# Projecting one batch ahead of the others, x plus positions without a DRAM copy, and scatters in smaller groups

**Profiler page.** How to read it: one execution, slowest core, us unless ns; L and a number is a source line. 1 busy time by engine, 2 the same in 40 slices (tenths; PEclk the granted TensorE clock), 3 DMA queues, 4 the chain that set the end, 5 groups by cost and what they waited for, 6 DMA issues and landing times.

```text
span 1035.7 us, 17544 instructions
## 1 busy us (share of the span) xinstructions
PE 879.2 (85%) x5433; PEld 291.8 (28%) x5433; DVE 741.6 (72%) x867; ACT 695.0 (67%) x1307; POOL 385.7 (37%) x509
## 2 busy tenths in 40 slices
PE   1647068999899999989999989899999999899960
PEld 1534001111123333323333323333333333222110
DVE  6622788899897778767777777777777787678125
ACT  2334101888687877887778867877788777887860
POOL 5223264384511334436232405263333344262310
PEclk9968555999899999999999989999999999999885
DMA  7754241012102231203131321212122311010197
GB/s 214 208 222 145 85 129 58 22 43 64 55 22 70 70 119 52 71 28 88 38 88 39 91 93 51 80 50 81 50 80 70 115 57 50 9 56 9 34 146 149
DMA packets 74181, 82.91 MB, mean 80 GB/s; under 512 B 12286, under 2 KB 57982, under 8 KB 73966
## 3 DMA queue, kind: packets, MB, share of 16 engines
q1 hardware_dynamic: 51768, 51.21, 16.8%
q0 software_dynamic: 16528, 28.08, 10.6%
q10 hardware_dynamic: 5798, 2.51, 0.9%
HBM read 49.71 MB, written 35.75 MB: 83 GB/s over the span
## 4 chain that ended last, share of the span: by engine, by line
PE 46%; issue 15%; DVE 7%; DMA 7%; POOL 6%; SPq 4%; ACT 4%; ACTq 0%; DVEq 0%; POOLq 0%
PE bank L827 16%; PE bank L873 16%; DVE row_max L1172 5%; PE bank L898 5%; PE bank L893 5%; DMA X<-y_rows 4%; PE bank L862 3%; ACT probs L1048 3%; POOL y_rows L1356 2%; DMA work<-attn_sums 1%; SPq L706 1%; SPq L717 1%; DMA attn_sums<-sums 1%; POOL XP L1376 1%; PE bank L888 1%
## 5 line engine op out<-in xcount | busy, mean ns | idle before, releaser
L1172 DVE TENSOR_REDUCE row_max<-bank 128x1 f32<-128x1024 f32 x512 | 615.0, 1220 | 172.8 <-PE bank L827 165.9
L1048 ACT ACTIVATE probs<-bank 128x512 f32<-128x512 f32 x1024 | 546.1, 600 | 111.2 <-PE bank L862 110.5
L827 PE MATMUL bank<-KS,QS 48*128 48x512 bf16 x1024 | 322.0, 403 | 34.2 <-DMA QS<-q_parts_rows 12.6
L862 PE MATMUL bank<-QS,KS 51*128 51x512 bf16 x1024 | 323.3, 391 | 11.0 <-ACT probs L1048 7.8
L873 PE MATMUL bank<-probs,VS 128*32 128x512 f32 x2048 | 279.4, 618 | 0.8 <-ACT probs L1048 0.7
L1316 POOL COPY VS<-V 128x32 f32<-128x32 f32 x128 | 24.2, 208 | 414.5 <-PE bank L873 414.2
L827 PEld LDWEIGHTS bank<-KS,QS 48*128 48x128 bf16 x1024 | 60.9, 95 | 375.5 <-issue 201.5
L893 PE MATMUL bank<-XT,WB 128*128 128x512 f32 x184 | 102.0, 636 | 0.0
L1356 POOL DMA_INDIRECT y_rows<-YR,XR x92 | 89.9, 978 | 27.4 <-issue 21.0
L898 PE MATMUL bank<-WB,HID 128*128 128x128 f32 x736 | 94.4, 281 | 0.0
L898 PEld LDWEIGHTS bank<-WB,HID 128*128 128x128 f32 x736 | 85.6, 191 | 19.5 <-issue 10.2
(11 more groups left out here) (197 smaller groups left out, 532.7 us busy)
## 6 DMA issues: line engine op xcount, KB each, us to landing
slot_rows<-fill SPq DMA_DIRECT2D x1, 5934.0 KB, 26.4
XR<-slot_rows SPq DMA_DIRECT2D x23, 258.0 KB, 4.7
attn_sums<-sums SPq DMA_DIRECT2D x128, 32.0 KB
X<-y_rows POOLq DMA_DIRECT2D x2, 2048.0 KB, 19.5
q_parts_rows<-parts SPq DMA_DIRECT2D x24, 128.0 KB, 3.4
k_parts_rows<-parts SPq DMA_DIRECT2D x12, 256.0 KB, 3.2
KS<-k_parts_rows SPq DMA_DIRECT2D x32, 96.0 KB
QS<-q_parts_rows SPq DMA_DIRECT2D x64, 48.0 KB
```

The costliest lines, as they stand in the source:

```text
L827: last = mm(bank[:, 2 * (i % 2) + c, :], QS[rows, q:q + P], KS[rows, k:k + CH], start=True, stop=True)
L862: mm(logits_bank(t, u, wide, ffn), KS[rows, k:k + P], QS[rows, q:q + CH], start=True, stop=True).then_inc(tile_ready, 1)
L1048: nc.scalar.activation(probs[:, t % 2, u, :], logits_bank(t, u, wide, has_ffn), ACT.Exp).then_inc(tile_out, 1)
L1172: v_.tensor_reduce(row_max[:, half, n:n + 1], two_banks(2 * (i % 2)), AX_X, ALU.max).then_inc(item_read, 1)
```

**Starting point.**

| | before |
|---|---|
| median of 3 runs | 1040.66 us |
| the profiled execution: time / span | 1037.54 / 1035.7 us |
| mean granted TensorE clock | 0.917 of full speed |
| PE / DVE / ACT / POOL busy | 879.2 / 741.6 / 695.0 / 385.7 us |
| DMA, mean over the span | 82.91 MB, 80 GB/s |

**Reference program.**

```python
def reference(x, ...):
    xn = _layernorm(x, axis=-1)
    return x + attn(xn, rby, Wq, bq, ...) + ffn(xn, gate_w, ...)

def attn(x, ...):
    x = x + _pos_encoding(S, d, yellow)[None, :, :]
    Q, K, V = (proj(Wq, bq), proj(Wk, bk), proj(Wv, bv))      # B, 16, S, 8
    logits = einsum('bhqd,bhkd->bhqk', Q, K) / scale * scale_matrix
    out = einsum('bhqk,bhkd->bhqd', softmax(logits), V) * (1.0 + yellow * eps_adaptive)
    x = x + out.transpose(0, 2, 1, 3).reshape(B, S, d) @ Wo.T + bo
    return (x - mean) / sqrt(var + eps_rby) * gamma_rby + ln_beta

def ffn(x, ...):
    probs = softmax(xt @ gate_w + gate_b)                     # 1024 * 4 tokens, 8 experts
    mask = one_hot(top_k(probs, 2)).sum(axis=1) > 0
    h1 = relu(einsum('th,ehf->etf', xt, w1) + b1[:, None, :])  # f = 512
    out_e = einsum('etf,efh->eth', h1, w2) + b2[:, None, :]
    return einsum('eth,te->th', out_e, mask)
```

**Patch.**

- The two blocks become one. Batch 0 is normalised, projected, split (now by DVE), stored and loaded ahead; batch 1's projection follows beside the routing; those of batches 2 and 3 are taken in pieces between the products of the leading maxima (`beside_maxima`).
- The turned x plus positions is the sum of the turned tokens and the turned positions; `xp_rows` and its loads go away. `add_bias` makes XP from the tokens kept in SBUF and the positions, to which the bias is added once.
- `fill`, the 5.9 MB that initialise the slots, shares its SBUF with the buffers of the windows and is stored early; the copies of the expert weights go later.
- The scatters come in groups of 4 ahead of the windows and 12 in windows 0 to 3, rather than 8 throughout. The expert blocks start at window 5 rather than 6.
- At the end the last split of maxima goes between the two accumulating transfers.

```diff
-        xp_rows = nc.dram_tensor("xp_rows", (B, S, D), F32, kind="Internal").ap()
...
-        FFN_FIRST = 6
+        FFN_FIRST = 5
...
+                    store_q(sp, 0)
+                    sp.wait_ge(q_stored, NC * PARTS_STORES)
+                    sp.wait_ge(k_stored, PARTS_STORES)
+                    load_unit(0, halves=(0,))
+                    load_unit(1)
+                    store_parts(1)
+                    load_max(0)
+                    store_parts(2)
...
+                    load_max(1)
+                    store_parts(3)
+                    load_unit(2)
+                    load_max(2)
+                    load_unit(3)
...
+                    def beside_maxima(i, v):
+                        n = (v * ITEMS + i - 3) // 2
+                        if i % 2 == 0 or not 0 <= n < 6 * len(LATE):
+                            return
+                        b, piece, c = LATE[n // 6], n % 6 // NC, n % NC
+                        if piece == 0:
+                            project_q(b, c)
+                        elif piece == 1:
+                            project_k(b, c)
+                        else:
+                            project_v(b, c)
...
                     for i in range(ITEMS):
                         max_item(i, 0, 0)
+                        beside_maxima(i, 0)
                     pe.wait_ge(ones_in, 2 * 16)
                     for v in range(1, LEAD):
                         for i in range(ITEMS):
                             max_item(i, v, v, turned=5)
                             if i == 3:
                                 turn_max(v - 1, 4)
+                            beside_maxima(i, v)
+                    pe.wait_ge(k_read, 2 * B - 1)
+                    pe.wait_ge(v_read, B)
...
+                    act.wait_ge(q_parts, 1)
+                    take_q(1)
+                    first_q(1)
...
+                    act.wait_ge(q_parts, 3)
+                    take_q(3)
+                    take_turned(0)
+                    first_q(3)
+                    act.wait_ge(k_parts, 3)
+                    take_k(3)
+                    first_k(3)
+                    second_q(3)
+                    second_k(3)
...
+                    normalise(0)
...
+                    split(0, q32, q_read, q_parts)
+                    split(1, k32, k_read, k_parts)
+                    take_v(0)
+                    normalise(3)
...
                     for i in range(ITEMS):
                         reduce_item(i, 0, 0)
                     negate(0, 0)
+                    take_v(2)
+                    for i in range(ITEMS):
+                        reduce_item(i, 1, 1)
+                        if i == ITEMS - 4:
+                            take_v(3)
+                    negate(1, 1)
...
                     def add_bias(b):
-                        pool.wait_ge(xp_in, (b + 1) * 16)
-                        tt(XP[:], XP[:], over_rows(bo_row), ALU.add).then_inc(xpb_ready, 1)
+                        if b:
+                            pool.wait_ge(y_ready, b)
+                        pool.wait_ge(bias_joined, 1)
+                        tt(XP[:], channels(b), pe_[:], ALU.add).then_inc(xpb_ready, 1)
...
+                    ROWS = (4, 4, 4, 4, 12, 12, 12, 12)
...
                     for t in range(STEPS):
                         stage_v(0, t)
-                    load_weights(0)
-                    place_rows(0, range(0, 2 * ROWS))
+                    split(1)
+                    pool.wait_ge(slots_ready, 1)
+                    pool.wait_ge(fill_stored, 16)
+                    rows_of(0)
+                    split(2)
+                    rows_of(1)
                     split_max(0)
-                    place_rows(0, range(2 * ROWS, 3 * ROWS))
+                    rows_of(2)
+                    split(3)
+                    rows_of(3)
...
-                    split_max(NW - 1)
 
                     add_bias(LAST)
...
                     for s in range(2):
+                        if s:
+                            split_max(NW - 1)
+                            pool.wait_ge(ffn_added, 16)
                         pool.dma_start(X[:], y_rows[s * B * S:(s + 1) * B * S].rearrange("(t p) d -> p t d", p=P),
                                        accum_op=ALU.add).then_inc(ffn_added, 16)
-                        pool.wait_ge(ffn_added, (s + 1) * 16)
```

More of the change, by code:

```diff
@@ new lines, in store_q, with store_k @@
+        def store_q(eng, b):
+            eng.wait_ge(q_parts, b + 1)
+            for n in range(PARTS):
+                for c in range(NC):
+                    eng.dma_start(q_parts_rows[b:b + 1, n, :, c].rearrange("o d h s -> h (o d) s"),
+                                  parts[:, 0, n, c * CH:(c + 1) * CH]).then_inc(q_stored, 16)
+        def store_k(eng, b):
+            eng.wait_ge(k_parts, b + 1)
+            for n in range(PARTS):
+                eng.dma_start(k_parts_rows[b:b + 1, n].rearrange("o d h s -> h (o d) s"),
+                              parts[:, 1, n, :]).then_inc(k_stored, 16)
@@ L666, in build, with xnT, xpT @@
             ids = XN[:, :, D].bitcast(U32)
-            flat = work[:].rearrange("p n s -> p (n s)")
+            wq, wk, wv = (sb(two, n, [P, D]) for n in ("wq", "wk", "wv"))
+            gw = sb(two, "gw", [P, E])
+            bv_row = sb(two, "bv_row", [P, D])
+            bqk = sb(two, "bqk", [P, 2])
+            rden = sb(two, "rden", [P, D // 2])
+            ang = sb(two, "ang", [P, NT, D // 2])
+            turns_ = sb(two, "turns_", [P, NT, D // 2])
+            half_sin = turns_
+            pe_ = sb(two, "pe_", [P, NT, D])
+            bn = sb(two, "bn", [P, TILES, 6])
+            mean_var = sb(two, "mean_var", [P, TILES, 2])
+            stat = sb(two, "stat", [P, 3, TILES])
+            FIRST, OTHERS = slice(0, NT), slice(NT, TILES)
+            var, std, rstd = (stat[:, i, :] for i in range(3))
+            b1_in = sb(two, "b1_in", [P, E, FT])
+            b2_in = sb(two, "b2_in", [P, E])
+            b2_rows = sb(two, "b2_rows", [E, D])
+            q32 = sb(two, "q32", [P, S])
+            k32 = sb(two, "k32", [P, S])
+            peT = work[:, 4, :]
+            def xnT(b):
+                return work[:, b, :]
+            def xpT(b):
+                return work[:, b if b else 1, :]
+            flat = shared
             def gate(n):
@@ L807, in _, with turn_tokens @@
                 def _(pe):
-                    mm = nc.tensor.matmul
+                    mm, turned = nc.tensor.matmul, nc.tensor.transpose
+                    def turn_tokens(b):
+                        if b == 1:
+                            pe.wait_ge(q_read, 1)
+                        if b == 2:
+                            pe.wait_ge(k_read, 1)
+                        if b == 3:
+                            pe.wait_ge(v_read, 1)
+                        pe.wait_ge(xn_ready[b], 1)
+                        to = two_banks(TURN_BANKS[b])
+                        for t in range(NT):
+                            last = turned(to[:, t * P:(t + 1) * P], XN[:, b * NT + t, 0:D], ident[:])
+                        last.then_inc(xn_turned, 1)
@@ new lines, in gate_logits, with project_q @@
+                    def gate_logits(b):
+                        pe.wait_ge(xnT_ready, b + 1)
+                        for t in range(NT):
+                            at = GATE_AT + (b * NT + t) * E
+                            last = mm(bank[:, 6, at:at + E], xnT(b)[:, t * P:(t + 1) * P], gw[:], start=True, stop=True)
+                        last.then_inc(gate_ready, 1)
+                    def project_q(b, c):
+                        if c == 0:
+                            pe.wait_ge(xpT_ready, b + 1)
+                            if b == 1:
+                                pe.wait_ge(xnT_ready, 2)
+                            if b >= 2:
+                                pe.wait_ge(q_read, 2 * b - 1)
+                            if b == 3:
+                                pe.wait_ge(k_read, 2 * b - 1)
+                        last = mm(bank[:, Q_BANKS[b] + c, :], wq[:], xpT(b)[:, c * CH:(c + 1) * CH], start=True, stop=True)
+                        if c == NC - 1:
+                            last.then_inc(q_ready, 1)
@@ new lines, in project_k @@
+                    def project_k(b, c):
+                        if c == 0:
+                            if b == 1:
+                                pe.wait_ge(xnT_ready, 3)
+                            if b == 2:
+                                pe.wait_ge(slots_ready, 1)
+                            if b == 3:
+                                pe.wait_ge(v_read, 3)
+                        last = mm(bank[:, K_BANKS[b] + c, :], wk[:], xpT(b)[:, c * CH:(c + 1) * CH], start=True, stop=True)
+                        if c == NC - 1:
+                            last.then_inc(k_ready, 1)
@@ new lines, in project_v @@
+                    def project_v(b, c):
+                        if c == 0:
+                            if b == 0:
```

(161 more changed lines are left out.)

499 lines of the change are left out of this document (176 added, 323 removed).

**Outcome.** Faster: a run takes 2.4% less time than it did.

The changed kernel takes 1016.99 us, the median of 4 runs (1014.09 to 1019.57), against 1041.58 us before in the same session (4 runs, 1040.23 to 1043.31). The ratio is 0.976, with a 95% interval of 0.9719 to 0.98: faster by 24.6 us, where 44 us were forecast. In the later session of the experiments two of the 13 runs of the kernel before took 1250 us at a granted clock of 0.64, and it is compared by its other 11, with a median of 1042.93 us (1038.12 to 1048.24).

What follows compares the result with a forecast made beforehand. In the front, DVE's reductions were taken to set the pace; the 32 windows, the larger part, to stay unchanged. 1040.7 - 36 (front) - 8 (end) = 997 us, range 983 to 1014, chance of faster 0.94.

Steps and rivals of the forecast that it cites:

- The main cause of the gain: Front: only batch 0's split and store stay ahead of the maxima; first window near 138 us rather than 174, 36 us less.
- two sizes: Front: reductions start near 94 us rather than 135; 39 us for 32 reductions, 2.5 for value evictions, 2 to 5 for waits.
- the 32 windows stay as they are: Windows, the larger part: unchanged; scatters only move and the expert blocks go one window earlier.
- The strongest way to the other side: First windows: GpSimd, with up to twelve scatters, hands maxima over late while TensorE's clock stays low; 1050 us; slower 0.04.
- The other half of it: First windows: TensorE's clock, 0.50 from 110 to 180 us, stays low, part of giving back all 44 us and more.
- The end: After the windows: bias joining skips an 8.24 us wait, adding transfers start some 14 us earlier, removing a 6.91 us wait; 8 us.
- the move of the last split behind the first transfer: End: joining the bias no longer stands behind the last split of maxima; counted within the 8 us.

**Why the prediction was right in direction and wrong in size.**

**The main cause of the gain was named.** It said that the first batch's maxima no longer wait for the other three, which starts window 0 at about 138 us rather than 174. Measured: 137.63 us, against 173.82. That the order does it was shown by putting only the order back: with all four batches projected and stored first, and everything else of the change kept (x plus positions without DRAM, one block, the tail), window 0 started at 170.60 us and the kernel took 1049.2 us instead of 1017.0. Of the 36.2 us, 33.0 are the order.

**Inside that term two sizes were off and cancelled.** The reductions were forecast to start at 94 us and to need 44 us until window 0. They started at 88.9 and needed 48.7, so that the 138 us came out as forecast partly by luck. The start was set by DVE, which was busy with the routing until 88.9 us; batch 0's parts, forecast for 60 us, were stored by 54.2 us. Of the 44 us, 39 were the 32 reductions. The 39 us were carried over from a stretch in which DVE set the pace. With a projection's piece put between two items, PE set it for most of the way: 41.05 us busy out of 48, at a granted clock of 0.61, with 2.00 us for a piece at 0.50 (1.2 GHz). In the 10 us before that, PE had been busy for only 2.07 us, at 0.50 too.

**The step that failed is that the 32 windows stay as they are, since the scatters only move.** The forecast gave the windows no loss, and none to the copies of the expert weights, which the change also moves. From window 0's sums to window 31's it took 801.3 us before and 820.9 us after. The main cause is the order of transfers on SyncE. Five of the seven copies, which before were all issued by 37.2 us, now stood behind unit 3's loads, among the windows, and were issued from 186.75 us on. There they stood ahead of the store of the sums and of the load of window 3's maxima, and made that store's issue take 13.43 us instead of 2.5. TensorE waited 16.7 us for maxima that had been split by 193.0 us and were needed at 203.6. Moving only the copies, back to the front into a gap where SyncE issued nothing (b2's behind the load of window 0's maxima), took the wait away and brought the kernel to 994.0 us, 23.0 us less than the change as it was, 18.4 of them at this one place by the profiled executions. That this is close to the 997 us predicted for the change is in part chance, since the end did not give what was forecast.

The Trainium skill bears on this. Its page "DMA: Bandwidth & Descriptors", section "Anatomy of one DMA — SWDGE (gpsimd) path", says that a semaphore wait happens on the issuing sequencer before dispatch, not in the DMA engines. The trace agrees: SyncE itself stood at loads of maxima for 53.3 us in four waits that ended between 116 and 240 us, the longest of 34.9 us, and all that follows in its order stood with it; this is how copies written ahead of the windows came to be issued at 186.75 us. The loss itself was no such wait: from 186.75 to 214.45 us SyncE was issuing transfers without a break. With the copies early it stood even longer at loads of maxima between the same times, 69.7 us in six waits, and TensorE did not wait at window 3.

**The strongest way to the other side had the right symptom and the wrong engine.** It said that GpSimd, with twelve scatters a window, hands the maxima over late. The maxima of window 3 were late, but not from GpSimd. It ended their split at 193.0 us, some 6 us after ScalarE had turned them and with scatters between, but 10.6 us before they were needed, and from the start of their load's issue to their use it took 5.9 us. With its scatters untouched, the wait at window 3 went away once the copies were moved. The other half of it, a low granted clock through the first windows, did not come either: from 137 to 203 us the clock was 0.91, against 0.92 in the first 66 us of the windows before. Only after TensorE had begun to stand still at 203.6 us did it fall, to 0.50 from 209 to 224 us, and it was back at 1.00 from 226 us on.

**The end gave 4.8 us rather than 8 in the last stretch, and cost 4.7 us ahead of it.** That the joining of the bias no longer waits for DRAM, and that the first half's result no longer waits 6.91 us for the transfers, was right; of the 6.9 us some 2 went to the sums' loads: the first half's division waited for them and started 2.5 us after window 31's sums instead of 0.5. These loads now run beside the second transfer; that this is what slows them no run shows. But the prediction took the move of the last split behind the first transfer for a gain. The loads of that split's maxima then take 9.89 us to issue instead of 4.02, and TensorE waits 4.7 us at window 31. With the copies early and the split put back ahead of the transfers, that wait was gone, but the first half's result waited 5.93 us again and the total, 992.7 against 994.0 us, cannot be told apart. So this move is even within the spread of the runs.

In sum, by the profiled executions (their spans differ by 19.8 us, the medians by 24.6): 34.6 us less until window 0's sums, 19.6 us more in the windows, 4.8 us less at the end. The 19.6 are 18.4 at window 3 and 5.0 at window 31, less 3.8 spread over the others.

**What to carry to other kernels.**

When work is moved out of a prologue, look for the transfers that it hid and follow each to the place in its queue where it now stands: a bulk copy that cost nothing in front can stand ahead of a small load that the next step needs. An in-order queue shows this in the trace as a load issued long after its data were ready, so compare the end of the producer with the start of the issue, not with the landing. And a stretch that one engine paces keeps its length only as long as what is put beside it leaves that engine the slowest.

**What was not expected of the hardware.**

The time to issue the same transfers varied several times over in these runs, with what had been issued ahead of them or ran beside them. Four stores of sums took SyncE 2.5 us to issue in a quiet stretch and 13.43 us behind the weight copies; six loads of maxima of 2 KB took 4.0 us, and 9.8 to 9.9 us beside an accumulating transfer. Of the five copies themselves, the three of w2 took 7.04 us to issue, and that of b1, 16 KB, took 4.21 us. With the copies moved to the front, right behind the store of the slots' 5.9 MB and the copy of w1, the four of w2 took 30.03 us; before the change, ahead of that store, they took 16.22 us.

TensorE's granted clock stayed at 0.50 from 90 to 110 us although PE was busy for 9.71 and 10.00 us of the two 10 us. The page "TensorE: Matmul & The Clock Gate" of the Trainium skill, section "What's actually happening", says that activity releases the throttle; the trace shows the release only at 125 us (0.50 from 124 to 125 us, 1.00 from 126 to 127), after TensorE had been busy without a gap from 100 to 118 us and idle from 118.3 to 120.2. With the weight copies moved and the same products in the same order it was 0.55 from 100 to 110 us and 0.79 from 110 to 120. No run here shows what held it back.
